# A mixture of experts inside a two-layer decoder: from all experts for all tokens to 15 tiles of sorted tokens

## The chip, the cores and the metric

The kernel runs on one core of a Trainium2 chip. The time is the device time of one execution, in microseconds (us). The engines of the core are named as the profile names them: PE (TensorE, matrix products; PEld is its weight load), DVE (VectorE), ACT (ScalarE), POOL (GpSimd) and SP (SyncE, which here only issues DMAs). PSUM is the memory that PE writes; it has eight banks.

## What is computed

A post-norm decoder of two layers over 32 sequences of 128 tokens with 128 channels. Layer 0: self-attention with 16 heads, cross-attention to 77 context rows, and a mixture of 8 experts of which each token uses 2. Layer 1: linear attention, a sampled cross-attention with 5 places per head, and a spiking feed-forward. After each of the six parts comes x = layernorm(x + part(x)). The part that changes is the mixture of experts:

```python
gates = softmax(xt @ gate_w)                      # (tokens, 8)
top_v, top_i = top_k(gates, 2)
top_v = top_v / sum(top_v)
h = gelu(einsum('nd,edf->enf', xt, fc_w))         # f = 512, every expert for every token
eo = einsum('enf,efd->end', h, proj_w)
out = sum over the two chosen experts of top_v * eo
```

## The kernel before

The 32 sequences are worked on in eight groups of four (B = 4, so 512 tokens a group). The work of a group is cut into a first half, "x" (layer 0: self-attention steps `a1` 0 to 21, cross-attention steps `a2` 0 to 21, gates, expert steps `m`), and a second half, "y" (layer 1). A round of the program runs the x half of group n beside the y half of group n-1; the first round has an x half only, the last a y half only. So there are nine stretches: one x-only round, seven full rounds, one y-only round.

All engines walk one list, ORDER, made by `schedule()` (L136 to L167): the x steps in a row, and behind each x step the y steps that the table `after` names. Every engine issues its instructions in that order and waits on semaphores; nothing is reordered, so an instruction that waits holds back all that stands behind it on its engine. The `mm` helper has the line L459, so most matrix products share it; they are told apart by their tiles.

Of the x half: `attention` runs 16 chunks of four heads for each of the two attentions. For `a1` a chunk is a mask product on POOL (L841), a product of 512 columns on PE, a bias add and a row maximum on DVE (L970, L973), a subtraction on POOL (L868), exp on ACT, four transposes (L503) and four products on PE. For `a2` the maximum and the subtraction are both on DVE (L976, L977).

The experts (`m` steps): for each expert e four products of the weight chunk w3_fc with the whole transposed group xT (128x512, 512 columns), Gelu by ACT (L750) into hT, then 16 products of 128 columns with w3_proj, and four DVE instructions (L1078) that add the result, times the gate weight gw, to ys. All expert weights stay in SBUF. The step `gates` is a chain of small DVE instructions (L1008 to L1034). Four `tab` steps (key and value tables for the y half, DVE L1042 to L1051) stand beside the experts. The step `end` normalizes the sum into xs2, with which the y half of the next round begins (`xT3`).

Of the y half: linear attention (`kv4` to `norm4b`), then `sample_places` in four parts (`place` 0 to 3, DVE L1115 to L1162 on 128x320), which go out to the DRAM tensor u_rows and come back spread over 80 partitions (`hit`, 400 KB per head, ring of 4). Per head the step `head` holds a comparison on DVE (L1268), 60 small products on PE (the gather, tab and hit), two multiplications on DVE (L1175, called weight below) and two additions on POOL (L894). DVE's weight of head h waits for the POOL addition of head h-2. Four `score` and four `mix` steps follow quarters of the heads. Then come `c5T`, `y5`, `norm5`, `xT5`, `h6`, `square`, `y6`, `spikes` and `out`, each of which needs the one before. SP issues the loads of the next group (`xin`) behind the stores of `out`.

## Time and profile before

| | us |
|---|---|
| median of 3 runs | 1969.97 (1965.65 to 1971.04) |
| the profiled execution, own time | 1952.85 |
| its span, first to last instruction | 1951.0 |
| PE busy | 1589.1 (81%) |
| DVE busy | 1406.8 (72%) |
| ACT busy | 668.6 (34%) |
| POOL busy | 641.3 (33%) |
| DMA, all queues | 69.94 MB |

Seven rounds repeat with a period of 228.6 us. A round is read here from the transposes of xin (1111.4 us in the one used below) to the next ones (1340.0). Its stages are called A (from the transposes of xin to the normalized output of self-attention), B (from there to the normalized output of cross-attention) and C (from there to the next transposes of xin: gates and experts). "Idle before" in a row is the time the engine had nothing to do ahead of it, with the instruction that ended the wait.

### The profile page before, as it was taken

The numbers are of one execution on the slowest core, as the hardware profiler recorded it, in microseconds if no ns is written. First come the engines' busy times: TensorE is split into PE (matmuls) and PEld (weight loads), VectorE is DVE, ScalarE is ACT, GpSimd is POOL, SyncE is SP. The second block draws the span as 40 slices with busy tenths as digits, with TensorE's granted clock in tenths as the row PEclk, the third lists the DMA queues.
The fourth block names the chain that finished last, engine by engine and source line by source line (L and its number), as shares of the span: only waits on it lengthen the run. The fifth ranks groups of instructions, "written<-read, shape, count | busy, mean of one in ns | idle before, by whom it ended". The sixth has DMA issues, their size and how long they took to land. (4 is left out here: it accounts for less than half of the span.)

```text
span 1951.0 us, 38505 instructions
## 1 busy us (share of the span) xinstructions
PE 1589.1 (81%) x15488; PEld 1231.8 (63%) x15488; DVE 1406.8 (72%) x3223; ACT 668.6 (34%) x1367; POOL 641.3 (33%) x914
## 2 busy tenths in 40 slices
PE   6779877997879979798798987899787987879353
PEld 4656667666666657676585666766576765767242
DVE  4534878678786778767786687867878677876585
ACT  4433422434233433334333343243423343333100
POOL 7301633034420544106431164304442063410031
PEclk9889978999789978899898998899878997989756
DMA  6000021000310012000220002100031001200040
GB/s 201 1 1 1 1 79 61 1 15 1 96 44 1 15 34 88 18 1 15 61 78 1 15 1 88 52 1 15 15 90 35 1 15 36 86 18 7 0 138 6
DMA packets 27558, 69.94 MB, mean 36 GB/s; under 512 B 3160, under 2 KB 14456, under 8 KB 27000
## 3 DMA queue, kind: packets, MB, share of 16 engines
q1 hardware_dynamic: 27384, 67.49, 11.3%
q8 instruction: 125, 2.05, 0.4%
q14 instruction: 49, 0.40, 0.1%
HBM read 64.73 MB, written 2.75 MB: 35 GB/s over the span
## 5 line engine op out<-in xcount | busy, mean ns | idle before, releaser
L459 PE MATMUL ps<-KM,qT 128*128 128x308 f32 (+1 forms) x512 | 244.0, 569 | 64.3 <-DVE Pq L977 37.2
L459 PE MATMUL ps<-pt,VM 96*128 96x128 f32 (+1 forms) x2048 | 290.5, 290 | 4.1 <-issue 4.1
L459 PEld LDWEIGHTS ps<-pt,VM 96*128 96x128 f32 (+1 forms) x2048 | 268.2, 205 | 7.6 <-issue 5.5
L894 POOL TENSOR_TENSOR scratch<-scratch 128x160 f32<-128x160 f32 x256 | 144.5, 578 | 383.0 <-DVE scratch L1175 382.2
L831 POOL TENSOR_TENSOR vare<-mv,power 128x4 f32<-128x4 f32 x48 | 9.7, 202 | 775.8 <-DVE mv L948 775.8
L459 PE MATMUL ps<-xT,w_fc 128*128 128x512 f32 x512 | 241.9, 611 | 25.2 <-ACT hT L750 25.2
L459 PEld LDWEIGHTS ps<-w_proj,hT 128*128 128x128 f32 x2048 | 235.9, 192 | 16.3 <-issue 16.3
L699 ACT ACTIVATE Pq<-Pq 128x512 f32<-128x512 f32 (+1 forms) x256 | 140.1, 547 | 304.3 <-POOL Pq L868 159.5
L459 PEld LDWEIGHTS ps<-tab,hit 80*128 80x128 bf16 x7680 | 215.0, 98 | 39.8 <-DVE hit L1268 22.5
L459 PE MATMUL ps<-tab,hit 80*128 80x32 bf16 x7680 | 216.6, 180 | 27.6 <-DVE hit L1268 20.3
L459 PE MATMUL ps<-w_proj,hT 128*128 128x128 f32 x2048 | 237.8, 275 | 0.0
L841 POOL TENSOR_TENSOR KM<-kT,early 128x512 f32<-128x512 f32 (+1 forms) x256 | 227.3, 897 | 16.8 <-PE ps L459 10.6
L750 ACT ACTIVATE hT<-ps 128x512 f32<-128x512 f32 x256 | 151.3, 597 | 233.2 <-PE ps L459 233.0
L503 PEld LDWEIGHTS ps<-early,Pq 128*77 128x77 f32 (+1 forms) x1024 | 128.6, 150 | 138.7 <-ACT Pq L699 70.7
L688 ACT COPY pt<-ps 128x512 f32<-128x512 f32 (+1 forms) x256 | 148.4, 580 | 187.2 <-PE ps L503 185.5
L503 PE MATMUL ps<-early,Pq 128*77 128x128 f32 (+1 forms) x1024 | 165.2, 286 | 53.9 <-ACT pt L688 39.3
L868 POOL TENSOR_TENSOR Pq<-Pq,mx 128x512 f32<-128x512 f32 x128 | 139.4, 1089 | 116.9 <-DVE mx L973 116.8
L459 PEld LDWEIGHTS ps<-xT,w_fc 128*128 128x128 f32 x512 | 86.9, 194 | 141.4 <-ACT hT L750 100.9
L459 PEld LDWEIGHTS ps<-KM,qT 128*128 128x128 f32 x512 | 86.7, 206 | 107.2 <-issue 65.3
L1175 DVE TENSOR_TENSOR scratch<-ps,w 128x320 f32<-128x320 f32 x256 | 117.1, 482 | 44.9 <-PE ps L459 44.6
L1078 DVE SCALAR_TENSOR_TENSOR xb<-ps,gw,xb 128x128 f32<-128x128 f32 x224 | 63.0, 344 | 95.0 <-PE ps L459 94.8
L1268 DVE TENSOR_SCALAR hit<-hit,keys 80x2560 bf16<-80x2560 bf16 x128 | 121.5, 949 | 9.0 <-DMA hit<-u_rows 8.9
(158 smaller groups left out, 2156.4 us busy)
## 6 DMA issues: line engine op xcount, KB each, us to landing
hit<-u_rows SPq DMA_DIRECT2D x128, 400.0 KB, 3.5
xin<-in_x_dram SPq DMA_DIRECT2D x8, 256.0 KB, 3.0
w_fc<-in_L_ffn_fc_w_dram SPq DMA_DIRECT2D x1, 2048.0 KB, 17.6
out_dram<-xs SPq DMA_DIRECT2D x16, 128.0 KB, 1.8
late<-in_late_dram SPq DMA_DIRECT2D x1, 1453.0 KB, 11.1
ctxin<-in_ctx_dram SPq DMA_DIRECT2D x8, 154.0 KB
hT<-in_mask_BxS_if_dram SPq DMA_DIRECT2D x1, 1232.0 KB, 13.0
bias<-in_c_bias_dram SPq DMA_DIRECT2D x1, 1024.0 KB, 8.0
```

Of the source, the lines that this page charges most:

```text
L459: return pe.matmul(o, lhsT, rhs, start=start, stop=stop)
L503: m = pe.transpose(ap(("PT", s, k))[0:nk, n * P:(n + 1) * P], Pq[:, k % 4, n, 0:nk], ident[:, :])
L688: act.copy(dst, ap(name) if src is None else src).then_inc(em(name), 1)
L699: act.activation(Pq[:, k % 4, :, 0:nk], Pq[:, k % 4, :, 0:nk], ACT.Exp).then_inc(probs.sem, 1)
L750: act.activation(hT[:, e % 2, c, :], ap(name), ACT.Gelu).then_inc(em(name), 1)
L831: pool.tensor_tensor(vare[:, :], mv[:, :, 1], power[:, 1, :], ALU.add).then_inc(done.sem, 1)
L841: pool.tensor_tensor(KM[:, i % 4, :, 0:nk], spread_rows(kT[:, b * nk:(b + 1) * nk], HC), headmask[:, c * HC:(c + 1) * HC].unsqueeze(2).bro ...
L868: pool.tensor_tensor(Pq[:, k % 4, :, :], Pq[:, k % 4, :, :], mx[:, k % 4, :].unsqueeze(2).broadcast_to([P, HC, P]), ALU.subtract)\
L894: pool.tensor_tensor(kvs[:, h % HH, 2 * p:2 * p + 2, :, :].rearrange("q b n e -> q (b n) e"), gwt[:, k % 4, :, :, 0, :].rearrange("q b n e ...
L1078: m = dve.scalar_tensor_tensor(out=ys[:, b, :], in0=ap(name)[:, b * P:(b + 1) * P], scalar=gw[:, b, e:e + 1], in1=(ys if e else xs)[:, b, ...
L1175: dve.tensor_tensor(gwt[:, k % 4, :, :, :, :].rearrange("q t n s e -> q t (n s) e"), src, bc(w, 2 * E), ALU.mult).then_inc(em(name), 1)
L1268: dve.tensor_scalar(rows, rows, keyrow[0:NR, 0:1], None, ALU.is_equal)\
```

## The change

Each token is now sent only to its two experts. DRAM gets two arrays of 15 x 128 rows, slots_in and slots_out. Tile i < 8 belongs to expert i; the seven tiles behind them belong to whichever experts have more than 128, 256 or 384 tokens, so 15 tiles always hold all 1024 token and expert pairs, and all 15 are always computed.

- `gates` makes the two one-hot choices; a new step `rank` counts on PE (products with a strict triangle and with ones, `earlier`) how many tokens come ahead of each one, and `slots` on DVE turns it into the slot numbers `seat` and the expert numbers of the seven tiles, `expert`.
- `send`: POOL writes the rows xs to slots_in with 8 indirect DMAs (two per sequence). `t0`: SP reads the seven expert numbers out of SBUF into registers, loads weights for three of the seven tiles (w_fc and w_proj of a chosen expert, 256 KB each, into SBUF of tiles that are free then), waits for the sent rows and loads all tiles into rows_in with four DMAs.
- The `m` steps go over tiles: per tile four products of 128 columns, one Gelu, four products of 128 columns. PE transposes the rows of four tiles at a time, ACT copies them. ACT copies the results of four tiles into rows_out (which is KM's memory), and SP stores them to slots_out with two DMAs.
- `fetch` (y half, in `a1` 0 to 3 of the next round): POOL brings back two rows per token with 8 indirect DMAs. `norm3` (y, at `a1` 5): DVE adds the two rows with their shares and makes the moments; `norm3b` normalizes. The x step `end` is empty now.
- The table `after` is rewritten: the y steps from `xT3` to `off` come six chunks later, `place` 1 to 3 move from `a1` into `kv2`, `prep2` and `a2` 0, the heads are split into `hit`, `gat` (PE) and `wgt` (DVE and POOL); 9 gathers stand in `a2` and 7 in `gates`, `rank` and `send`, where 15 and 1 stood.

```diff
+        "gates": [("gat", 9), ("wgt", 8)], "rank": [("hit", 10), ("gat", 10)],
+        "send": [("wgt", 9), ("score", 1), ("hit", 11), ("wgt", 10), ("gat", 11), ("hit", 12), ("wgt", 11), ("mix", 1),
...
-    steps += ["xT2", "gates"] + [("m", i) for i in range(2 * NE + 2)] + ["end"]
+    steps += ["xT2", "gates", "rank", "send", "t0"] + [("m", i) for i in range(NT + 2)] + ["end"]
...
+                elif step == "t0":
+                    sp.wait_ge(expert_ready.sem, expert_ready.at(g, 1))
+                    for j in range(NDYN):
+                        of_tile[j] = sp.value_load(expert[0:1, j:j + 1], min_val=0, max_val=NE - 1)
+                    for j in range(NSLOT):
+                        load_weights(g, j)
+                    sp.wait_ge(sent.sem, sent.at(g, 16 * 2 * B))
+                    by_tile = slots_in.rearrange("(t p) d -> p t d", p=P)
+                    for k, part in (0, (0, 4)), (0, (NE, NE + 4)), (1, (4, NE)), (1, (NE + 4, NT)):
+                        sp.dma_start(rows_in[:, slice(*part), :], by_tile[:, slice(*part), :])\
+                            .then_inc(rows_here[k].sem, 16)
...
+                    for b in range(B):
+                        for k in range(2):
+                            pool.indirect_dma_start(slots_in, bass.IndirectOffsetOnAxis(ap=seat[:, k, b:b + 1], axis=0),
+                                                    xs[:, b, :], None).then_inc(sent.sem, 16)
...
+                for c in range(NF):
+                    m = mm(ap(name)[:, c * P:(c + 1) * P], w[:, c * P:(c + 1) * P], rowsT[:, i * P:(i + 1) * P])
...
+            def weighted_sum(g):
+
+                dve.wait_ge(rows_fetched.sem, rows_fetched.at(g, 16 * 2 * B))
+                for k in range(2):
+                    for b in range(B):
+                        m = dve.scalar_tensor_tensor(out=ys2[:, b, :], in0=fetched[:, k, b, :],
+                                                     scalar=share[:, k, b:b + 1], in1=(ys2 if k else xs)[:, b, :],
+                                                     op0=ALU.mult, op1=ALU.add)
```

PE from the gate products (w_gate) on, before: one gather (tab and hit) stands ahead of them, and the first expert (w_fc with xT) comes right behind.

```order
258 L459 MATMUL ps<-tab,hit 128x32 x60
259 L459 MATMUL ps<-w_gate,xT 128x128 x4
260 L459 MATMUL ps<-xT,w_fc 128x512 x4
261 L459 MATMUL ps<-late,cT 96x256 x2
262 L459 MATMUL ps<-xT,w_fc 128x512 x4
263 L459 MATMUL ps<-w_proj,hT 128x128 x16
```

The same place after the change (picks and earlier are the counting products, moe the token rows, with their transposes at L686; qT now holds weights of a chosen expert).

```order
273 L550 MATMUL ps<-w_gate,xT 128x128 x4
274 L550 MATMUL ps<-tab,hit 128x32 x60
275 L550 MATMUL ps<-picks,earlier 128x32
276 L550 MATMUL ps<-picks,earlier 128x24
277 L550 MATMUL ps<-picks,earlier 128x16
278 L550 MATMUL ps<-picks,earlier 128x8 x5
279 L550 MATMUL ps<-tab,hit 128x32 x360
280 L686 MATMUL ps<-early,moe 128x128 x4
281 L550 MATMUL ps<-moe,w_fc 128x128 x4
282 L550 MATMUL ps<-moe,qT 128x128 x4
283 L550 MATMUL ps<-w_proj,pt 128x128 x4
```

Seven gathers and the counting now stand between the gate products and the first tile.

SP at the end of a round, before: the output is stored and the next group is loaded.

```order
30 L451 DMA out_dram<-xs 128x2x128 [waits layer_norm2_ready]
31 L451 DMA out_dram<-xs 128x2x128
32 L429 DMA xin<-in_x_dram 128x4x128 [waits inputs_used]
33 L430 DMA ctxin<-in_ctx_dram 77x4x128
34 L440 DMA u_rows<-uT 80x512 [waits sample_rows_spread2,sample_rows_spread1,sample_rows_spread3,sample_rows_spread0,bank5_emptied]
```

The same place after:

```order
120 L523 DMA slots_out<-KM 128x2x128 [waits bank3_emptied]
121 L523 DMA slots_out<-KM 128x2x128
122 L542 DMA out_dram<-xs 128x2x128 [waits layer_norm2_ready]
123 L542 DMA out_dram<-xs 128x2x128
124 L523 DMA slots_out<-KM 128x2x128 [waits bank3_emptied]
125 L523 DMA slots_out<-KM 128x128
126 L497 DMA xin<-in_x_dram 128x4x128 [waits inputs_used]
```

The load of xin still stands behind the output's store, and behind the last store of expert rows too.

POOL at the start of a round, before: mask products (KM), values (VM), residual (xb), then subtractions (Pq).

```order
187 L841 TENSOR_TENSOR KM<-kT,early 128x512 [waits bank1_emptied]
188 L841 TENSOR_TENSOR KM<-kT,early 128x512
189 L825 TENSOR_TENSOR VM<-hT,rows 128x8x8 [waits bank3_emptied]
190 L825 TENSOR_TENSOR VM<-hT,rows 128x8x8 x3
191 L814 TENSOR_TENSOR xb<-xin,rows 128x512 [waits layer_norm_ready,bank0_emptied]
192 L841 TENSOR_TENSOR KM<-kT,early 128x512 x2
193 L868 TENSOR_TENSOR Pq<-Pq,mx 128x512 [waits row_maxima_ready]
```

The same place after:

```order
200 L959 TENSOR_TENSOR xb<-xin,rows 128x512 [waits layer_norm_ready,bank0_emptied]
201 L988 TENSOR_TENSOR KM<-kT,early 128x512 [waits expert_rows_stored2]
202 L1042 DMA scratch<-slots_out,seat 128x128 [waits expert_rows_stored2,expert_rows_stored3,expert_rows_stored1,expert_rows_stored0]
203 L1042 DMA scratch<-slots_out,seat 128x128
204 L988 TENSOR_TENSOR KM<-kT,early 128x512 [waits expert_rows_stored3]
205 L1015 TENSOR_TENSOR Pq<-Pq,mx 128x512 [waits row_maxima_ready]
206 L1042 DMA scratch<-slots_out,seat 128x128 x2
207 L988 TENSOR_TENSOR KM<-kT,early 128x512 [waits bank0_written]
208 L1015 TENSOR_TENSOR Pq<-Pq,mx 128x512 [waits row_maxima_ready]
209 L1042 DMA scratch<-slots_out,seat 128x128 x2
```

The fetches stand between the mask products and subtractions of the first chunks.

## Rows read from the trace of the kernel before

**Rows 1.** Busy time by stretch: A, B, C, the round, the first round's C.

```profile
core 0: us, PE busy (x) PEld busy (x) DVE busy (x) ACT busy (x) POOL busy (x), PEclk, DMA share, GB/s
1111.40:1187.60 76.20, 58.64 (x336) 43.39 (x333) 63.62 (x133) 33.41 (x71) 44.29 (x54) 0.93 0.06 15
1187.60:1262.40 74.80, 61.91 (x1138) 54.63 (x1138) 63.13 (x137) 22.94 (x56) 30.20 (x51) 0.90 0.24 77
1262.40:1340.00 77.60, 74.32 (x465) 53.63 (x466) 49.21 (x135) 27.40 (x44) 4.49 (x8) 0.96 0.03 10
1111.40:1340.00 228.60, 194.87 (x1939) 151.66 (x1937) 175.95 (x402) 83.75 (x171) 78.98 (x112) 0.93 0.11 33
119.50:185.80 66.30, 64.05 (x349) 45.07 (x350) 23.38 (x70) 21.10 (x35) 0.00 (x0) 0.96 0.00 1
```

**Rows 2.** PE in time order, stage C: start us, us, engine line op, idle before.

```profile
1034.75 1.81 PE L459 MATMUL ps<-tab,hit 80*128 80x32 bf16 x60
...
1054.25 3.69 PE L459 MATMUL ps<-xT,w_fc 128*128 128x512 f32 x8
...
1058.67 3.74 PE L459 MATMUL ps<-w_proj,hT 128*128 128x128 f32 x32
```

**Rows 3.** DVE in time order, stage C of the same round.

```profile
1032.68 1.11 DVE L955 TENSOR_SCALAR xs<-xb,mv,rs 128x128 f32<-128x128 f32 x4 [1.42 <-POOL rs L833]
...
1038.49 0.19 DVE L1008 COPY Pq<-ps 128x32 f32<-128x32 f32 x1 [1.40 <-PE ps L459]
...
1042.40 0.82 DVE L1184 TENSOR_TENSOR scratch<-scratch,q 128x640 f32<-128x640 f32 x1
...
1045.14 0.87 DVE L1042 SCALAR_TENSOR_TENSOR Pq<-rows,keys,ps 96x256 f32<-96x256 f32 x2 [0.53 <-PE ps L459]
...
1048.41 0.24 DVE L1193 TENSOR_REDUCE scratch<-scratch 128x16 f32<-128x80 f32 x1
...
1050.10 1.48 DVE L1200 TENSOR_REDUCE o<-scratch 128x32 f32<-128x160 f32 x4
```

**Rows 4.** Groups by line: in B (L1268, L1175), in C (the others).

```profile
L1268 DVE TENSOR_SCALAR hit<-hit,keys 80x2560 bf16<-80x2560 bf16 x16 | 15.2, 950 | 0.0
...
L1175 DVE TENSOR_TENSOR scratch<-ps,w 128x320 f32<-128x320 f32 x28 | 12.8, 482 | 4.0 <-PE ps L459 3.9
...
L1078 DVE SCALAR_TENSOR_TENSOR xb<-ps,gw,xb 128x128 f32<-128x128 f32 x24 | 6.8, 344 | 7.1 <-PE ps L459 7.1
...
L1268 DVE TENSOR_SCALAR hit<-hit,keys 80x2560 bf16<-80x2560 bf16 x1 | 0.9, 875 | 0.0
```

**Rows 5.** The last round's end, y half alone: all engines in time order.

```profile
1911.99 1.11 PE L660 MATMUL ps<-early,o 128*128 128x128 f32 x4 [6.93 <-DVE o L1200]
...
1948.25 0.91 SPq L451 DMA_DIRECT2D out_dram<-xs  x2
```

**Rows 6.** SP in time order, end of a round: start us, us of the issue.

```profile
1106.77 0.49 SPq L429 DMA_DIRECT2D xin<-in_x_dram  x1
```

**Rows 7.** DMA issues of the whole span: engine, count, KB each, median us to landing.

```profile
hit<-u_rows SPq DMA_DIRECT2D x128, 400.0 KB, 3.5
xin<-in_x_dram SPq DMA_DIRECT2D x8, 256.0 KB, 3.0
```

**Rows 8.** POOL in time order, start of stage A.

```profile
1115.35 2.04 POOL L841 TENSOR_TENSOR KM<-kT,early 128x512 f32<-128x512 f32 x2
1117.35 1.07 POOL L825 TENSOR_TENSOR VM<-hT,rows 128x64 f32<-128x64 f32 x4
```

**Rows 9.** DVE in time order: places in stage A, then the start of stage B.

```profile
1164.48 1.73 DVE L1115 TENSOR_TENSOR scratch<-scratch 128x320 f32<-128x320 f32 x2
...
1192.79 0.48 DVE L976 TENSOR_REDUCE mx<-ps 128x4 f32<-128x308 f32 x1 [4.36 <-PE ps L459]
```

**Rows 10.** Busy time while the weights load, and at the start of stage B.

```profile
25.00:30.00 5.00, 3.90 (x23) 2.57 (x24) 2.28 (x5) 2.38 (x5) 5.00 (x6) 1.00 1.06 273
1187.60:1200.00 12.40, 10.98 (x195) 7.79 (x196) 7.58 (x14) 2.53 (x5) 6.76 (x11) 0.72 0.39 117
```

More of the change, by code:

```diff
@@ L26 @@
 NF = 4
+NT = 2 * NE - 1
+NDYN = NE - 1
+NSLOT = 3
 NS = 5
@@ L116, in plan_products @@
     banks.product("gate", 3)
-    for i in range(NE * NF):
+    banks.product("rank", 3)
+    for name in ("rows", 0), ("tab", 0), ("rows", 1), ("tab", 1), ("rows", 2), ("rows", 3), ("tab", 2), ("tab", 3):
+        banks.product(name, 0)
+    for i in range(NT):
         banks.product(("h", i), 1 + i % 2)
-    for b in range(B):
-        banks.product(("tab", b), 0)
-    for e in range(NE):
-        banks.product(("expert", e), 3 if e < NE - 1 else 1)
+    for q in range(NQ):
+        banks.product(("expert", q), 3)
     for name, bank in (("xT", 3), 4), (("kv4", 0), 6), (("kv4", 1), 7), ("q4T", 5), (("kvsum", 0), 4), \
@@ L441, in second @@
                     sp.wait_ge(u_stored.sem, u_stored.at(g, 16))
-                elif step[0] == "head" and step[1] < H:
+                elif step[0] == "hit":
                     h = step[1]
@@ new lines, in mixed @@
+            def mixed(g, i):
+                q, n = divmod(i, 4)
+                e, j = divmod(i, 2)
+                name = ("expert", q)
+                if n == 0:
+                    pe.wait_ge(em(name), bank_free(g, name))
+                pe.wait_ge(em(("h", i)), product_read(g, ("h", i)))
+                w = proj_slot[e % NSLOT] if j else w3_proj[:, e, :, :]
+                for c in range(NF):
+                    m = mm(ap(name)[:, n * P:(n + 1) * P], hT[:, i % 2, c * P:(c + 1) * P], w[:, c, :],
+                           start=(c == 0), stop=(c == NF - 1))
+                if i == tiles(q)[-1]:
+                    m.then_inc(wr(name), 1)
```

342 lines of the change are left out of this document (240 added, 102 removed), and 14 rows, old and new, of the table after.

## The prediction

> **What bounds the kernel now.** I read the busy time by stretch first [rows 1]: the period of 228.6 us holds 194.9 us of PE and 176.0 of DVE. Then I ask which engine is full in each stage. A: DVE 63.6 of 76.2 us against PE 58.6. B: DVE 63.1 and PE 61.9 of 74.8, both nearly full. C: PE 74.3 of 77.6, DVE 49.2. So only C is bound by PE alone. The change takes work from PE in C, moves y work between all stages, and puts new chains through POOL, SP and DRAM. The question is what comes late next, so I follow the chains from T0, the end of the normalization that closes B (1032.7 + 1.1 = 1033.8 us [rows 3]).
>
> **PE in C.** Eight matrix products of the trace are four in the program. An expert's first product costs 3.5 us for 4 x 512 columns, its second 3.6 for 16 x 128, so 128 columns cost 0.22 us either way [rows 2]. Before: 8 x 7.1 = 57 us. After: 15 tiles x 8 x 0.22 = 26.8, plus 15 transposes at about 0.11 = 1.7, plus small counting products, 0.5. PE sheds 28 us a round, 8 x 28 = 224 in all. This sum is certain (15 tiles are always computed); whether the round becomes shorter is not.
>
> **DVE.** L1078 leaves C: 32 instructions a round, 8.3 us with their gaps (six groups of four hold 6.8 busy [rows 4]). The weighted sum comes back in A with 8 of them, 2.2. `slots` adds about 20 small instructions at 0.23 (17 of them stand between 1038.5 and 1042.4 [rows 3]), 4 us. So DVE keeps 174 of its 176 us. If its idle time does not shrink from 52.6 us, the period stays. I therefore go through the stages by chains.
>
> **C after the change,** in us from T0. The gate copy came at 4.7 with a gather of 1.8 ahead of it [rows 2, 3]; without it, 2.9. Thirteen links give the choices at 5.9, the weight of head 8 (two of 0.48 [rows 4]) 6.8, twelve links `seat` at 9.6, the tile numbers and the comparison of head 10 (0.88 [rows 4]) 11.6. Then POOL issues 8 indirect DMAs. The trace has none. Bounds for one: 0.49, as SP's issue [rows 6], and 2.5, two and a half of POOL's own 128x512 operations at 1.0 [rows 8]; I take 1.2, nearest to that operation, since POOL has to make the addresses itself. They end at 19.2. DVE meanwhile has 5 comparisons and 7 weights (0.88 to 0.96 each), two scores of 2.1 and a mix of 3.1 [rows 3], 18 us, but the weight of head 11 waits for POOL's addition of head 9, which is queued behind the DMAs and ends at 20.3: a stall of 3. `send` ends on DVE at 32.5; share, mix 2 and score 3 at 38.2; table 0 (3.2 [rows 3]) 41.4; mix 3 44.4.
> Rows arrive earlier and are covered by that: head 11's gather ends at 17.5 and lets SP go; seven register reads, not in the trace (0.1 to 2 each; I take 0.7, a little over an issue), end at 22.5; eight issues at 0.49 at 26.5; 0.5 MB lands after 3.5 [rows 7], or behind 1.57 MB of weights at 273 GB/s [rows 10], at 30. With transposes and copy the tiles start at 31.5 to 33.5. PE needs tiles 0 to 3 and table 0 done (about 9 us) ahead of `c5T`, which waits until 44.4 for mix 3. The cover is 2 to 3 us; with reads of 2 us each it is gone and C grows by 6.
> From `c5T` the y chain is serial. The last round shows it bare: 1912.0 to 1948.25, 36.3 us [rows 5]. Tiles and tables 1 and 2 stand between its links on PE and DVE; I add 4 (2 to 8). `out` is normalized at 84.7. Only then SP stores it (0.9), issues the last two row stores (1.0) and xin (0.5), which lands after 3.0 [rows 5 to 7]: 90.1 against 77.6, **+12.5**. Before, PE had two experts left when `out` was done, and xin was hidden; now PE ends its last tile near 80 and stands still.
> Beside that, every such hole costs clock: after the pause at the start of B the granted clock was 0.72 over 12.4 us [rows 10]. I leave that in the added 4 and in the range.
>
> **A.** POOL is full at its start: until the last fetch it has six mask products, values, residual and three subtractions, 11.4 us [rows 8], from 3.3 on (when kT is there), plus 8 x 1.2: 24.3, landing 1.8 later, 26.1. DVE has done 5 chunks at 1.35 by then and waits at `norm3`, and all later chunks behind it. Its work in A: 63.6 - 11.0 (`place` 1 to 3, 24 instructions of some 0.45 [rows 9]), old and new normalization alike: 52.6. So 26.1 + 45.8 + 11 idle (it had 12.6) = 82.9, **+6.7**. Ends: with 0.49 per fetch +1.1; with 2.5, +17.
>
> **B.** PE loses six gathers at 1.8 and gains one set of transposes: 51.6. DVE loses 6 comparisons, 6 weights, 2 scores and 2 mixes, 21.5, and gains the places, 11.0: 52.6. The places stand ahead of chunk 0, 10 us where DVE idled 4.4 [rows 9]. With the idle that each had (PE 12.9, DVE 11.7 less 4.4) the stage is 64.5 by PE and 60 by DVE; I take 65, **-9.8**.
>
> **Sum.** A round: +6.7 - 9.8 + 12.5 = +9.4, seven of them +66. First round, where the expert stage has no y work: 26 to the first tile, 33 for the tiles and tables, 5 to xin = 64 against 66.3 [rows 1], -2. Last round: it need not wait for xin (-10), but stores, 8 fetches, their landing and the weighted sum are open (+16). Total +70. The profiled execution has a span of 1951 us and a time of 1952.9: 2023 by its own measure. The median of the runs is 1970, 17 above, and gives **2040 us**.
>
> **A rule against this change.** The comparison of a head covers 2560 bf16 elements in 0.88 us, a float32 operation of 320 takes 0.48 [rows 4], and beside POOL's additions its mean in B is 0.95 instead of 0.88. So the two engines disturb each other, and after the change five comparisons run while POOL makes its DMAs.
> The Trainium skill (SBUF — State Buffer, "SBUF: two separate sides") says that GpSimd cannot write the descriptors of its DMAs while such a fast DVE operation holds the shared port. By that rule the 8 sends would last up to 4.4 us longer, which moves C by as much, and the total to 2071. Without it the sum stays at 2040.
>
> **Rivals.**
> 1. *The freed PE time comes through, faster.* For it: PE is what fills C, and DVE had 28 us of idle there. Against it: DVE's total and the bare chain of 36.3 us. It decides by the price of a POOL DMA: at 0.49, A is +1.1; if B follows DVE (60) -14.9; C without the stall and with 2 instead of 4, +7.4. -6.4 a round, -7 at the ends: 1918 us. Chance 0.20.
> 2. *POOL's DMAs are dear,* 2.5 each (the rule above goes this way). They hold the mask products at the start of A and DVE's weight 11 in C: +10.4 in each, +21 a round, +21 at the ends: about 2210 us. Chance 0.12.
> 3. *Even,* gain in B and losses in A and C equal: 1970. Chance 0.06.
> That the change does not do what it says can be left out: the tile loop has fixed length, the products are simply fewer.
>
> **The numbers.** The forecast's own case, slower by this chain (1976 to 2130; its ends are B at 60, the added idle of 2 to 8, reads of up to 2 us) has 0.62. The range 1925 to 2130 leaves out most of rival 2 and the far end of rival 1. A difference of 0.3% is about what a measurement of this kernel can tell from no change. Slower by more than that 0.74, within 0.06, faster 0.20.
>
> **What would show it.** In the new profile: PE busy down by some 220 us in all while DVE's is within 20 of before; C about 90 us from T0 to the transposes of xin, with PE idle for some 10 us just ahead of them, ended by the DMA of xin behind `out`; DVE idle at the weighted sum for several us, ended by the fetches; B near 65. Wrong in the first place if a POOL DMA takes far from 1.2 us, if `c5T` starts well before 44 us after T0, or if rows or weights come late and PE waits for them at the tiles.

## The result: 246 us slower, from stages A and C

The kernel after takes 2215.3 us (median; 2211.7 to 2222.4) against 1969.6 before: ratio 1.126, 95% interval 1.122 to 1.129. The profiled execution has a span of 2211.6 us against 1951.0. So the sign was right and the size was not: +70 us was forecast, and 2215 lies outside the range.

Busy time by stretch of a steady round of the kernel after: A, B, C and the round, as in [rows 1].

```profile
core 0: us, PE busy (x) PEld busy (x) DVE busy (x) ACT busy (x) POOL busy (x), PEclk, DMA share, GB/s
989.87:1083.10 93.23, 66.26 (x330) 46.16 (x330) 54.28 (x116) 32.71 (x70) 52.04 (x62) 0.83 0.02 6
1083.10:1155.50 72.40, 55.46 (x782) 45.77 (x782) 55.92 (x117) 22.68 (x55) 23.02 (x39) 0.83 0.27 76
1155.50:1255.48 99.98, 61.64 (x768) 56.48 (x768) 64.66 (x169) 24.79 (x39) 21.72 (x28) 0.74 0.28 82
989.87:1255.48 265.61, 183.36 (x1880) 148.41 (x1880) 174.86 (x399) 80.18 (x164) 96.78 (x128) 0.80 0.19 54
```

A is 17.0 us longer, B 2.4 shorter, C 22.4 longer; the round is 265.6 instead of 228.6 us. The round of the kernel before that is used here is one of the shortest: the period is not 228.6 us throughout, its six full rounds that can be measured take 228.6 to 232.9 (median 231.8), since B takes 74.8 to 79.0. On average over the six the round grew by 35.3 us. DVE has the forecast work (174.9 us, forecast 174). PE lost only 11.5 busy us a round instead of 28: its granted clock fell from 0.93 to 0.80, and what is left runs slower.

PE in time order in the same round: the transposes that mark the stages (round start, y's first norm used, y's second norm, B, C, y's third norm, next round).

```profile
989.87 1.11 PE L555 MATMUL ps<-early,xin 128*128 128x128 f32 x4 [11.05 <-DMA xin<-in_x_dram]
...
1030.24 0.66 PE L555 MATMUL ps<-early,xs 128*128 128x128 f32 x4 [0.31 <-DVE xs L1120]
...
1064.20 0.66 PE L555 MATMUL ps<-early,xs 128*128 128x128 f32 x4 [0.45 <-DVE xs L1120]
...
1083.16 1.12 PE L555 MATMUL ps<-early,xs 128*128 128x128 f32 x4 [5.32 <-DVE xs L1120]
...
1155.60 1.11 PE L555 MATMUL ps<-early,xs 128*128 128x128 f32 x4 [2.65 <-DVE xs L1120]
...
1219.18 0.66 PE L555 MATMUL ps<-early,xs 128*128 128x128 f32 x4 [2.25 <-DVE xs L1120]
...
1255.48 1.11 PE L555 MATMUL ps<-early,xin 128*128 128x128 f32 x4 [10.54 <-DMA xin<-in_x_dram]
```

These points cut each round in six pieces: A1 (xin to xT3, y's first norm used), A2 (to xT4), A3 (to the start of B), B, C1 (T0 to xT5), C2 (to xin). From here on I give each piece as the median of the third to the seventh round. The same cuts in the kernel before give 7.2, 32.8, 36.3, 75.6, 32.8, 44.7, together 231.8 (B varies between 74.8 and 79.0 there, and by as much in many runs below; a B of 78.4 has a granted clock of 0.86, one of 74.8 has 0.90; which causes which, I did not settle).

DVE in A, in time order: a score's row maximum, the weighted sum in a steady round, and the same line in the last round, when only y is left.

```profile
1278.04 0.69 DVE L1138 TENSOR_REDUCE mx<-Pq 128x4 f32<-128x512 f32 x1
1283.52 4.51 DVE L1239 SCALAR_TENSOR_TENSOR xb<-scratch,share,xs 128x128 f32<-128x128 f32 x4 [4.80 <-DMA scratch<-slots_out,seat]
1288.07 1.14 DVE L1239 SCALAR_TENSOR_TENSOR xb<-scratch,share,xb 128x128 f32<-128x128 f32 x4
...
1339.03 0.95 DVE L1149 RECIPROCAL rden<-pv 128x128 f32<-128x128 f32 x1 [7.65 <-ACT pv L849]
...
2066.69 1.14 DVE L1239 SCALAR_TENSOR_TENSOR xb<-scratch,share,xs 128x128 f32<-128x128 f32 x4 [12.31 <-DMA scratch<-slots_out,seat]
```

POOL: one of the sends of C; then the last fetch and the operations beside the weighted sum.

```profile
1167.38 1.82 POOL L1030 DMA_INDIRECT slots_in<-xs,seat  x1 [0.30 <-issue]
...
1281.10 0.94 POOL L1042 DMA_INDIRECT scratch<-slots_out,seat  x1 [0.31 <-issue]
1282.06 1.05 POOL L988 TENSOR_TENSOR KM<-kT,early 128x512 f32<-128x512 f32 x1
1283.06 1.05 POOL L1015 TENSOR_TENSOR Pq<-Pq,mx 128x512 f32<-128x512 f32 x1
...
1286.06 1.03 POOL L988 TENSOR_TENSOR KM<-kT,early 128x512 f32<-128x512 f32 x1
```

DVE in C (T0 is 1155.5): the gate copy, `seat`, the weight of head 11, the gates' share, mixes 2 and 3.

```profile
1159.49 0.19 DVE L1173 COPY Pq<-ps 128x32 f32<-128x32 f32 x1 [3.95 <-PE ps L550]
...
1165.53 0.17 DVE L1218 TENSOR_SCALAR seat<-Pq 128x8 uint32<-128x8 f32 x1
...
1178.28 0.97 DVE L1371 TENSOR_TENSOR scratch<-ps,w 128x320 f32<-128x320 f32 x2 [5.28 <-POOL scratch L1056]
...
1192.60 0.17 DVE L1230 TENSOR_SCALAR gm<-gm 128x4 f32<-128x4 f32 x1 [1.16 <-ACT gm L876]
...
1196.91 0.24 DVE L1389 TENSOR_REDUCE scratch<-scratch 128x16 f32<-128x80 f32 x1 [3.72 <-ACT scratch L918]
...
1207.21 1.46 DVE L1396 TENSOR_REDUCE o<-scratch 128x32 f32<-128x160 f32 x4
```

SP at the end of C, after `out` (compare [rows 6]):

```profile
1250.47 0.89 SPq L542 DMA_DIRECT2D out_dram<-xs  x2
1251.41 1.02 SPq L523 DMA_DIRECT2D slots_out<-KM  x2
1252.47 0.44 SPq L497 DMA_DIRECT2D xin<-in_x_dram  x1
```

### The profile page after: what moved, and what is told of

Same layout as the page of the kernel before. It is cut to its first block and busy times, and to the rows that moved or that the text cites. A ratio compares the mean times of both kernels' runs of the same rounds, so it can differ in the third digit from the quotient of the medians.

```text
span 2211.6 us, 38261 instructions
## 1 busy us (share of the span) xinstructions
PE 1482.2 (67%) x15032; PEld 1201.2 (54%) x15032; DVE 1395.2 (63%) x3201; ACT 638.0 (29%) x1309; POOL 780.5 (35%) x1042
## 5 line engine op out<-in xcount | busy, mean ns | idle before, releaser
L550 PE MATMUL ps<-KM,qT 128*128 128x308 f32 (+1 forms) x512 | 275.3, 634 | 108.5 <-POOL KM L988 53.2
L1056 POOL TENSOR_TENSOR scratch<-scratch 128x160 f32<-128x160 f32 x256 | 152.2, 611 | 372.2 <-DVE scratch L1371 369.9
L550 PEld LDWEIGHTS ps<-pt,VM 96*128 96x128 f32 (+1 forms) x2048 | 259.7, 199 | 19.7 <-issue 15.4
L594 PE MATMUL ps<-early,Pq 128*77 128x128 f32 (+1 forms) x1024 | 169.4, 292 | 33.8 <-ACT pt L822 18.2
L550 PEld LDWEIGHTS ps<-KM,qT 128*128 128x128 f32 x512 | 94.5, 224 | 178.2 <-POOL KM L988 91.0
L1135 DVE TENSOR_TENSOR Pq<-ps,bias 128x512 f32<-128x512 f32 x128 | 87.2, 681 | 146.9 <-PE ps L550 109.6
L1467 DVE TENSOR_SCALAR hit<-hit,keys 80x2560 bf16<-80x2560 bf16 x128 | 116.4, 909 | 29.6 <-DMA hit<-u_rows 29.3
L1149 DVE RECIPROCAL rden<-pv 128x128 f32<-128x128 f32 x64 | 60.8, 950 | 93.5 <-ACT pv L849 93.5
L555 PE MATMUL ps<-early,xs 128*128 128x128 f32 x160 | 35.0, 356 | 121.5 <-DVE xs L1120 121.5
L1120 DVE TENSOR_SCALAR xs<-xb,mv,rs 128x128 f32<-128x128 f32 x192 | 64.7, 399 | 71.5 <-POOL rs L978 71.2
L886 ACT ACTIVATE pt<-ps 128x512 f32<-128x512 f32 x120 | 71.7, 597 | 126.8 <-PE ps L550 126.6
L822 ACT COPY xT<-ps 128x512 f32<-128x512 f32 x48 | 28.1, 585 | 268.7 <-PE ps L555 268.7
```

The costliest lines, as they stand in the source:

```text
L550: return pe.matmul(o, lhsT, rhs, start=start, stop=stop)
L594: m = pe.transpose(ap(("PT", s, k))[0:nk, n * P:(n + 1) * P], Pq[:, k % 4, n, 0:nk], ident[:, :])
L822: act.copy(dst, ap(name) if src is None else src).then_inc(em(name), 1)
L886: act.activation(hT[:, i % 2, :], ap(name), ACT.Gelu).then_inc(em(name), 1)
L1056: pool.tensor_tensor(kvs[:, h % HH, 2 * p:2 * p + 2, :, :].rearrange("q b n e -> q (b n) e"), gwt[:, k % 4, :, :, 0, :].rearrange("q b n e ...
L1120: m = dve.tensor_scalar(dst[:, b, :], src[:, b, :], mv[:, b, 0:1], rs[:, b:b + 1], ALU.subtract, ALU.mult)
```

## Experiments

Every run starts from the kernel after, except before_shift. fetch_plain, send_plain, send_plain_late, static and static_sp leave out part of the routing: they move and multiply as many rows, but not the chosen ones. The pieces are in us; the last column is the round.

| run | median us | ratio to before (95%) | A1 | A2 | A3 | B | C1 | C2 | round |
|---|---|---|---|---|---|---|---|---|---|
| after | 2215.3 | 1.126 (1.122 to 1.129) | 40.7 | 34.0 | 19.0 | 72.6 | 61.6 | 36.8 | 265.7 |
| x_early | 2186.4 | 1.113 (1.109 to 1.117) | 41.0 | 34.0 | 19.0 | 72.9 | 61.6 | 33.8 | 263.9 |
| x_early_stores | 2188.8 | 1.112 (1.108 to 1.116) | 40.7 | 33.9 | 19.0 | 73.5 | 63.2 | 32.2 | 263.1 |
| x_early_tab3 | 2172.8 | 1.107 (1.103 to 1.112) | 44.2 | 34.0 | 19.0 | 72.9 | 63.4 | 27.2 | 260.4 |
| warm | 2224.4 | 1.132 (1.128 to 1.135) | 38.3 | 34.0 | 20.3 | 73.5 | 61.8 | 39.2 | 268.9 |
| fetch_plain | 2153.1 | 1.093 (1.088 to 1.098) | 30.1 | 34.1 | 19.0 | 76.9 | 62.3 | 38.2 | 259.9 |
| fetch_hole | 2198.2 | 1.117 (1.111 to 1.124) | 36.0 | 34.0 | 19.0 | 76.5 | 64.3 | 36.5 | 265.6 |
| send_plain | 2239.8 | 1.139 (1.135 to 1.143) | 40.7 | 33.9 | 19.0 | 72.9 | 65.2 | 36.8 | 272.3 |
| send_plain_late | 2246.4 | 1.144 (1.137 to 1.150) | 40.8 | 34.0 | 19.0 | 72.8 | 67.0 | 36.8 | 270.3 |
| mix_first | 2212.3 | 1.125 (1.118 to 1.131) | 40.6 | 33.9 | 19.0 | 72.9 | 60.8 | 38.1 | 265.0 |
| untangle | 2172.3 | 1.105 (1.101 to 1.109) | 40.7 | 34.0 | 19.0 | 73.0 | 54.4 | 38.7 | 259.9 |
| heads_early | 2259.7 | 1.149 (1.143 to 1.156) | 40.9 | 34.0 | 19.0 | 86.3 | 57.3 | 36.5 | 273.9 |
| before_shift | 2000.8 | 1.019 (1.014 to 1.023) | 22.1 | 33.6 | 19.0 | 86.2 | 32.8 | 44.7 | 238.4 |
| untangle_x | 2129.3 | 1.084 (1.079 to 1.089) | 39.6 | 33.9 | 19.0 | 75.2 | 54.4 | 33.2 | 255.5 |
| packed | 2068.7 | 1.055 (1.049 to 1.060) | 35.7 | 34.5 | 23.0 | 65.0 | 54.3 | 33.2 | 245.9 |
| packed_rows | 2094.5 | 1.064 (1.062 to 1.066) | 41.3 | 34.6 | 23.0 | 65.2 | 59.6 | 25.6 | 249.2 |
| tail | 2139.6 | 1.087 (1.083 to 1.092) | 41.8 | 34.5 | 23.0 | 65.2 | 62.2 | 28.8 | 255.9 |
| static | 2308.2 | 1.173 (1.170 to 1.175) | 46.0 | 34.5 | 23.0 | 65.2 | 81.6 | 29.6 | 279.9 |
| static_sp | 2210.8 | 1.123 (1.121 to 1.125) | 46.0 | 34.5 | 23.0 | 65.2 | 69.0 | 27.5 | 266.9 |

### The hole at the round's start

x_early: in SP's program,

```
-                if step == "load":
+                if (step == "load" and g is START) or (step == ("m", 10) and g[1] + 1 < G):
+                    if step != "load":
+                        g = (g[0], g[1] + 1)
```

> Only SP's program changes: the load of the next group's xin is issued at tile 10 of the expert stage, some 30 us ahead of its place behind the two output stores. Theory 1 (the hole at the round's start is a cost of its own: PE stands 10.5 us until xin lands, behind `out` and the last row stores): the transposes of xin follow the last tile at once, the round loses 8 to 11 us, seven rounds 56 to 77, so about 2140 to 2160 us instead of 2215. Theory 2 (the y chain closes the round: the rows can be fetched only when SP has stored the last of them behind `out`, so the weighted sum stays where it is and PE's new start only waits later): the 10 us come back as idle time ahead of the weighted sum, 2200 or more. Either way POOL will stand at its first fetch for the row stores.

It gained 29 us, and the trace shows that the hole was still there. PE, and below it DVE, in that run:

```profile
1229.65 1.05 PE L552 MATMUL ps<-w_proj,pt 128*128 128x128 f32 x8
1237.13 1.09 PE L557 MATMUL ps<-early,xin 128*128 128x128 f32 x4 [6.43 <-DVE Pq L1253]
```

```profile
1235.09 1.11 DVE L1122 TENSOR_SCALAR xs<-xb,mv,rs 128x128 f32<-128x128 f32 x4 [1.40 <-POOL rs L980]
1236.12 0.87 DVE L1253 SCALAR_TENSOR_TENSOR Pq<-rows,keys,ps 96x256 f32<-96x256 f32 x2
```

PE now waited for table 3, whose product sits in the bank of xin's transposes, and which DVE reads only behind `out`. So neither theory had been tried. Storing the last rows ahead of the output (in SP's order `("y", "out")` behind `("x", ("m", NT + 1))`) added nothing:

> As the run with the early load of xin, and SP issues the last two row stores ahead of the two output stores instead of behind them. Theory 1 (what ends last at the round's start is POOL's fetches, held by the row stores): 3 to 5 us less a round than with the early load alone, 20 to 35 in all. Theory 2 (the fetches are held by POOL's own work, not by the row stores): within 1 us a round of it, under 7 in all.

x_early_tab3 moves that table: `-("m", 14): [("tab", 3)],` `+("m", 12): [("tab", 3)],`.

> The early load of xin again, and table 3 goes ahead of `out` (at tile 12 instead of 14). In the run with the early load alone PE waited 6.4 us for table 3, which DVE makes behind `out`, before it could write the bank of xin's transposes: so the hole was still there, only ended by something else. Theory 1 (the hole is the cost): now it is gone, PE starts within 1 us of its last tile, and xT5 to xin falls from 36.3 (32.2 with the early load) to 26 to 28; DVE starts the first chunk as soon as `out` is done; 2140 to 2160 us. Theory 2 (the weighted sum is held by the last row stores and POOL's fetches, and these by the y chain's end): xin to xT3 grows by what is won, 2175 to 2190.

C2 fell to 27.2, as theory 1 has it, but A1 grew by 3.5, as theory 2 has it, and the run gained 43 us where 55 to 75 were expected: 9.6 us a round won at the hole, a third given back at the weighted sum, and in some rounds C1 longer by 2. The trace shows how A1 grew: PE starts the new round before the y chain has ended, `out` is stored 10.4 us behind the transposes of xin, and POOL begins its fetches 14.4 us behind them instead of 10.9.

warm asks whether the slow clock behind the holes is a cost: a product of `ident` with 512 columns of `bias1`, whose result is overwritten, 6, 8 and 4 times ahead of PE's waits.

> Nothing is moved; PE makes products whose result is overwritten (6 of 128x512 f32 ahead of its wait for xin, 8 ahead of its wait for the first norm of x, 4 ahead of the second), in time in which it stands still. Theory 1 (the holes cost clock: behind each the granted clock is 0.50 to 0.74, and projections take 3.8 us instead of 1.9): transposes of xin to those of the linear attention 40.7 to 37 to 39, B 2 to 4 less, in all 4 to 6 us a round, 2175 to 2190 us. Theory 2 (chains on DVE, POOL and DMAs set these stretches, PE's speed behind the hole is hidden): within 1 us a round, 2208 to 2222.

The granted clock of A rose from 0.83 to between 0.87 and 0.91 and A1 fell by 2.4, but the added products ended after xin had landed and C2 grew by 2.4 and A3 by 1.3. Nothing was won, and B did not get shorter although its clock rose from 0.83 to 0.87. So as far as these products raised it in A and B, the low clock accounts for 2.4 us. In C the clock hardly moved (0.74 to 0.76 without the added products, 0.76 to 0.78 with them, 0.96 in the kernel before), so what it costs there stays open.

### POOL and the fetches

fetch_plain: `-pool.indirect_dma_start(fetched[:, k, b, :], None, slots_out, ...)` and, on SP, `+sp.dma_start(fetched[:, k, b, :], slots_out[at:at + P, :])`.

> The 8 indirect DMAs of a round's fetch leave POOL; SP issues 8 plain loads of the same 64 KB from fixed rows of `slots_out` instead (so the rows that are summed are not those of the tokens; the work is the same otherwise). Theory 1 (stage A grew by the fetches in POOL's queue: 9.7 us of issue between its mask products, the wait of 4.8 us at the weighted sum and the 3.4 us by which its first four instructions are long beside POOL): 8 to 11 us a round less, about 2140 to 2160 us in all. Theory 2 (A grew because its y steps stand 6 chunks later, and by the slow clock behind the hole): at most 3 us a round less, 2195 or more.

A1 is 10.6 us shorter; 62 us gained, the most of any single change. Theory 1 held in A and for the whole, but not for the round: B is 4.3 longer and the round only 5.8 shorter, and 18 of the 62 us come behind the last xin (406.3 against 424.7). The sum itself stayed slow, so it was not the DMAs that held it. DVE and POOL in that run:

```profile
1504.78 4.24 DVE L1242 SCALAR_TENSOR_TENSOR xb<-scratch,share,xs 128x128 f32<-128x128 f32 x4
1509.05 1.80 DVE L1242 SCALAR_TENSOR_TENSOR xb<-scratch,share,xb 128x128 f32<-128x128 f32 x4
```

```profile
1504.67 1.05 POOL L996 TENSOR_TENSOR KM<-kT,early 128x512 f32<-128x512 f32 x1
1505.68 1.10 POOL L1023 TENSOR_TENSOR Pq<-Pq,mx 128x512 f32<-128x512 f32 x1
1506.74 1.09 POOL L996 TENSOR_TENSOR KM<-kT,early 128x512 f32<-128x512 f32 x1
1507.79 1.08 POOL L1023 TENSOR_TENSOR Pq<-Pq,mx 128x512 f32<-128x512 f32 x1
```

fetch_hole leaves them on POOL at another place: `"load": [("fetch", 0), ("fetch", 1)], "prep1": [("fetch", 2)], ("a1", 0): [("fetch", 3)]`.

> The fetches move from behind chunks 0 to 3 of the first attention to the start of the round (two heads of it ahead of the transposes of xin, one behind the first mask products, one behind chunk 0), where POOL stands idle; the norm that uses them stays behind chunk 5, and nothing else moves. Theory 1 (A grew by the fetches' place in POOL's queue): transposes of xin to those of the linear attention fall from 40.7 to 31 to 34 us, nearly as with plain loads, the whole to 2150 to 2170. Theory 2 (they hold the first mask products instead, as the last rows land only when xin does): 37 or more, 2195 or more.

A1 lost 4.7, between the two theories; B is up to 5 longer in most rounds and C1 3 to 4 in half of them, and 17 us were left of the run's time.

### The sends and the queues of C

send_plain: 8 plain stores on SP in place of POOL's indirect ones, at the step `send`; send_plain_late has them at `t0`.

> The 8 indirect DMAs of a round's send leave POOL; SP issues 8 plain stores of the same 64 KB to fixed rows of `slots_in` instead (so the tiles hold other rows than those chosen; the work is the same otherwise). Theory 1 (the send is on the path by DVE's wait for POOL's addition at head 11, 5.3 us): C loses 4 to 6 us, the whole 28 to 42, about 2175 to 2187. Theory 2 (the weights of the heads are held by other things too, hits and gathers, so another wait takes its place): under 2 us a round, 2200 or more. Rows come earlier either way, and tiles with them, but `c5T` waits for mix 3 and not for tiles.

> As the run with plain stores in place of the send, but SP issues them behind all its loads of the heads' sample rows (just ahead of the reads of the tiles' experts). In the run before, SP stood at the plain stores until `seat` and could not fetch the rows of heads 11 to 14 ahead; that mixed a new wait with the removed one. Theory 1 (the 8 indirect DMAs on POOL are on the path by DVE's wait at head 11): T0 to the transposes ahead of the spiking layer falls from 61.5 to 64 us to 56 to 59, the whole to 2175 to 2190 us. Theory 2 (covered by other waits of the heads' chain): 2205 or more.

Both were slower. In the second DVE no longer waits at head 11, but the rows land later, and the waits show where the stall went (total us, times, longest). Waits of PE, DVE in the stretch around C:

```profile
PE ps L693 <- DMA moe<-slots_in: 8.5, 1, 8.5
...
DVE gm L1233 <- ACT gm L883: 8.4, 1, 8.4
...
DVE scratch L1392 <- ACT scratch L925: 3.7, 1, 3.7
```

ACT copies the first rows ahead of the gates' exponential, so DVE's chain of heads hangs on the rows by ACT's queue. mix_first asks what the stall is worth alone (`-("wgt", 11), ("mix", 1)` `+("mix", 1), ("wgt", 11)`):

> Only the order on DVE (and the exponential on ACT) in the send: mix 1, which waits for nothing from POOL, goes ahead of the weight of head 11, which waits 5.3 us for POOL's addition behind the indirect DMAs. Theory 1 (the stall is on the path): the 3.5 us of mix 1 fill it, and each of eight rounds is 3 to 3.5 shorter, about 2187 to 2192 us. Theory 2 (what follows waits for hits and gathers anyway): within 5 us of 2215.

Theory 2 (the 3 us by which the median is lower are within the spread of the runs). Mix 1 cut the wait at head 11 from 5.3 to 2.6 us, and of these 2.7, in most rounds 1.9 came back as waits for ACT: 1.4 for the gates' exponential, where most rounds of the kernel after have none, and 3.7 instead of 3.2 for that of mix 2. `c5T` came 0.7 earlier.

The wait for ACT is made of more than the copy. ACT in the kernel after, ahead of the exponential of mix 2 (L886 is the Gelu, L918 the exponential):

```profile
1192.59 1.28 ACT L886 ACT_TABLE_LOAD   x1
1194.63 0.60 ACT L886 ACTIVATE pt<-ps 128x512 f32<-128x512 f32 x1 [0.76 <-PE ps L550]
1195.24 1.28 ACT L918 ACT_TABLE_LOAD   x1
```

An ACT_TABLE_LOAD of 1.28 us stands at each change between Gelu and exponential: 5 in C1 and 45 in the run here, 31 in the kernel before. They make up 2.0 of the 3.7 us for which DVE waits here. untangle shortens the wait for POOL and takes those for ACT away. Its exponentials stand ahead of the first Gelu, mix 1 ahead of the weight of head 11, and the y steps two tiles earlier:

```
-    "t0": ["gate_exp", "gate_shares"], ...
+    "rank": ["gate_exp"], "t0": ["gate_shares"], ...
-    ("m", 0): [("mix", 2), ("score", 3)], ("m", 1): [("mix", 3)], ("m", 3): ["c5T"],
+    "send": [..., ("score", 2), ("mix", 2), ("gat", 15), ("wgt", 15), ("score", 3), ("mix", 3)], ("m", 1): ["c5T"],
```

> Mix 1 ahead of the weight of head 11; mixes 2 and 3 and score 3 ahead of the first tile instead of behind tiles 0 and 1; the exponential of the gates on ACT behind `rank`, ahead of the copy of the first rows; the y steps behind them two tiles earlier. In the kernel after, DVE waits 1.2 us for the gates' exponential and 3.7 for that of mix 2, both queued on ACT behind the copy of the rows and a Gelu. Theory 1 (C is set by DVE's serial chain to `c5T`, with POOL's and ACT's queues in it): `c5T` comes 7 to 9 us earlier, T0 to xT5 falls from 61.5 to 53 to 56, the whole 2150 to 2170 us. Theory 2 (the rows' chain, seat, 8 sends, store, reads, load, 35 us behind T0, stands ahead of everything on PE, since PE takes the first tile before `c5T`): xT5 loses 4 at most and what is won comes back as waits on the tiles; 2190 or more.

C1 fell by 7.2, and 43 us were gained, at the edge of theory 1. `c5T` starts 46.0 us behind T0 instead of 51.1 (medians), although tile 0 now starts at 40.1 instead of 34.9; the other 2 us lie behind `c5T`. One table load is left in C1, 17 in the run. So the waits for ACT count once the one for POOL shrinks with them; how much of it is the table loads, the copy or the earlier place of the y steps was not separated.

### B, and the order by itself

heads_early puts `("a2", 6): head(2), ("a2", 7): head(3), ("a2", 8): head(4), ...` up to head 13 into B.

> Heads stand closer in the second attention (12 comparisons, 12 weights, scores 0 and 1, mixes 0 and 1 in it, instead of 9, 7, 1 and 1), so that four heads, one score and one mix fewer are left behind T0. Theory 1 (C grew because this serial DVE work was moved from B, where DVE has 16.5 us of idle time, to behind T0, where it stands ahead of `c5T`): C loses 12 to 16 us, B grows by 5 to 8, the round is 6 to 9 shorter, the whole 2150 to 2170 us. Theory 2 (B is full: PE and DVE in turn; what leaves C comes back in B): 2205 or more.

It was 44 us slower: C1 lost 4.3 and B grew by 13.7. B of this run and, of before_shift, A and B:

```profile
1104.60:1191.00 86.40, 67.33 (x1022) 57.41 (x1022) 68.32 (x141) 23.04 (x56) 27.92 (x47) 0.76 0.28 78
```

```profile
896.70:971.40 74.70, 56.20 (x333) 40.84 (x331) 51.38 (x112) 32.65 (x70) 43.48 (x54) 0.96 0.00 1
971.40:1057.80 86.40, 65.89 (x1143) 56.36 (x1144) 75.99 (x158) 23.23 (x57) 29.92 (x51) 0.84 0.26 79
```

DVE's work in B grew by 12.4 us (55.9 to 68.3) and B by about as much. The idle time of 16.5 us is no reserve: it is made of waits between links (7.8 for gathers, 2.5 for sample rows, 2.4 for the output of a chunk, 1.4 for POOL's part of a norm, the rest short). What leaves C gives 4, as C1 has the rows' chain beside it: DVE, with less to do, now waits some 6.7 us for the gates' exponential behind the copy of the rows.

before_shift is the kernel before with the y steps of the kernel after (`("a1", 7): ["xT3"]` ... `("a2", 0): [("place", 3)]`, the 16 heads behind them in B):

> The kernel before, all eight experts for all rows, with only the order of the y steps changed: in the first attention they stand 6 chunks later, as in the kernel after, places 1 to 3 stand around the start of the second, and the 16 heads closer behind them, so that the expert stage is as it was. Theory 1 (the later order itself costs: y steps in the tail of A where no chunk covers them, places ahead of chunk 0 of B, as DVE is the serial resource): A and B together grow by 15 to 22 us a round, 2075 to 2125 us against 1968. Theory 2 (the machinery of rows costs, not the order; the y steps have the same neighbours only later): under 6 us a round, below 2010.

33 us slower: below theory 2's 2010, by 6.6 us a round where it has under 6. The split is clear: A is 74.7 (before 76.3, no loss from standing 6 chunks later), B 86 (before 74.8 to 79.0, with DVE's work up from 63 to 76), C unchanged. So the 17 us in A belong to the rows' machinery, the hole ahead of xin included, and not to the order. A1 is 22.1 here, 30.1 with plain fetches, 40.7 after: 10.6 for the fetches as POOL's DMAs, and 8.0 for the sum and its norm, which stood in C before, and the start behind the hole, which were not separated.

### Together

> The early load of xin, table 3 at tile 12, and the order of the send with mixes and scores ahead of tile 0, together. Alone they gave 43 us each. Theory 1 (two separate costs of C): they add up, 2125 to 2140 us. Theory 2 (both shorten only the way to the fetches, and with a y chain that ends before the tiles do, the last row stores and fetches decide): 2155 or more.

The two gains of 43 add up to 86, as in theory 1. packed adds earlier fetches, norm and places (`"prep1": [("fetch", 0), ("fetch", 1)], ("a1", 0): [("fetch", 2), ("fetch", 3)], ("a1", 3): ["norm3"]`, all that follows in A two chunks earlier, places in A's tail):

> The run before with the fetches behind the first mask products and chunk 0 (two and two), the norm that uses them behind chunk 3 instead of 5, all further y steps of the first attention two chunks earlier, places 0 to 3 in its tail and the heads where they were. Theory 1 (the y chain sets the round, and what is taken from its waits in A and from DVE at the start of B shortens it one for one): xin to xT3 37 to 39 instead of 44, B 62 to 66 instead of 72.5, the whole 2010 to 2060 us. Theory 2 (DVE's total with its chain ends, or POOL in the first chunks, is what is left): the fetches in a row push chunks 1 to 3 back by what the norm gains, B keeps 70 or more, 2100 or more.

2068.7 us, 9 above the range of theory 1: B is 65.0, with the places out of it. This is the fastest version found, 147 us better than the kernel after and still 5.5% slower than before. In it PE stands 7 us ahead of tile 0, since the copy of the rows now waits on ACT behind mix 3. PE in that run:

```profile
1354.92 1.12 PE L691 MATMUL ps<-early,moe 128*128 128x128 f32 x4 [1.27 <-DMA moe<-slots_in]
1363.08 2.07 PE L555 MATMUL ps<-moe,w_fc 128*128 128x128 f32 x8 [7.04 <-ACT moe L827]
```

packed_rows puts mix 3 behind that copy and the y steps back to their tiles; tail also takes spikes 2 to 4 and `out` into the next round's start (`"load": [("spikes", 2), ("spikes", 3), ("spikes", 4)], "prep1": ["out"]`).

> The packed order with mix 3 behind the copy of the first rows on ACT (in the packed run that copy stood behind the exponential of mix 3, and PE idle for 7 us between the rows' transposes and tile 0), and the y steps at the tiles where the kernel after has them. Theory 1 (tiles bound the end of C): up to 5 us a round less, about 2035 us. Theory 2 (the y chain ends C): c5T two tiles later on PE costs what the earlier tiles give, 2060 to 2080.

> On top of the packed order: the last links of the y chain (spikes 2 to 4 and `out`) stand at the start of the next round, where DVE waits for the first scores, with the y steps ahead of them spread over more tiles, and mix 3 behind the copy of the first rows on ACT instead of ahead of it (in the packed run PE stood 7 us between the transposes of the first rows and tile 0). Theory 1 (the y chain closes the round): C falls from 87.5 to 74 to 80 us and A grows by 0 to 4, a round near 236 to 240, the whole 1995 to 2030 us. Theory 2 (the rows' chain, 33 us from T0 to tile 0, and 15 tiles with their transposes and tables, some 45, fill C by themselves): C 82 or more, the whole 2045 or more.

Both lost (26 and 71 us against packed), packed_rows beyond both theories and tail as theory 2 has it. In packed_rows C did get shorter, 85.2 against 87.5, but A1 grew by 5.6. SP and POOL at the start of a round there (the transposes of xin are at 1172.49):

```profile
1182.90 0.89 SPq L547 DMA_DIRECT2D out_dram<-xs  x2
1183.83 1.03 SPq L528 DMA_DIRECT2D slots_out<-KM  x2
```

```profile
1186.88 1.05 POOL L1047 DMA_INDIRECT scratch<-slots_out,seat  x1 [2.55 <-DMA slots_out<-KM]
```

The tiles end earlier and the y chain later, so `out` is stored 10.4 us behind the transposes. POOL's part of its norm holds the mask products behind it, and the last row stores behind `out` hold the fetches, which start at 14.4 instead of 8.8. It is the price of x_early_tab3 again. In tail C is 91.0 and A1 grew by 6.1, with `out` stored 16.1 us into the round.

static and static_sp take routing out (no sends and reads; `-e = bass.ds(of_tile[j], 1)` `+e = slice(j, j + 1)`; rows from the input), heads between tiles 0 to 5; in static_sp SP loads the heads' rows first.

> The packed order with the rows' chain of the expert stage taken out: no sends, no register reads, tile j takes fixed experts, and its rows are loaded from the input x in memory as soon as the slots are counted (so the tiles hold other rows than those chosen; the number of loads, tiles and products is the same). The heads' steps then stand between the tiles 0 to 5 instead of ahead of tile 0. Theory 1 (what fills C is the latency from the choice of experts to the first tile, in which PE has only gathers to do): C falls from 87.5 to 70 to 78 us, the round to 228 to 236, the whole 1935 to 2000 us. Theory 2 (C is filled by DVE's heads and the y chain behind them, whatever the tiles do): C 84 or more, 2045 or more.

> As `static` (no sends, no register reads, fixed experts and rows of the input for the tiles, heads between tiles 0 to 5), but SP fetches the sample rows of heads 11 to 15 ahead of the tiles' loads, and the tiles' rows ahead of their weights; in `static` DVE stood 20 us a round at two of these loads. Theory 1 (the latency from the choice to the first tile fills C): C 70 to 78 us against the packed order's 87.5, the whole 1935 to 2000 us. Theory 2 (C is filled by DVE's heads and the y chain behind them, with their waits for PE, whatever the tiles do): C 84 or more, 2045 or more.

In static DVE waited for the heads' rows behind the tiles' loads in SP's queue. DVE in that run:

```profile
1199.36 0.88 DVE L1466 TENSOR_SCALAR hit<-hit,keys 80x2560 bf16<-80x2560 bf16 x1 [9.12 <-DMA hit<-u_rows]
...
1224.81 0.88 DVE L1466 TENSOR_SCALAR hit<-hit,keys 80x2560 bf16<-80x2560 bf16 x1 [11.14 <-DMA hit<-u_rows]
```

With that mended C is still 96.5 us, although tile 0 starts 22 us behind T0 instead of 40. DVE then waits some 8 us for the exponential of mix 1 in ACT's queue, now again between Gelus, and 7 table loads stand in C1. So taking the latency to the first tile away does not shorten C while heads and tiles alternate on in-order engines. How short C gets with another order of the two was not tried, so what routing alone costs in C stays open.

## Why the prediction was right in sign and wrong in size

Right: DVE's total; an indirect DMA at 1.2 us (measured 0.95 plus 0.30 to the next for a fetch, 1.19 plus 0.30 for a send); a register read at 0.7 (0.55 from one to the next); the bare chain plus its tiles, 40.3 us from `c5T` to the store (41.7); PE's 10 us hole ahead of xin; DVE's wait for the fetches (4.8 us, the sum at 27.8 instead of 26.1). The time is that of rival 2 (2210) by luck: its mechanism, 2.5 us for each of POOL's DMAs, is false. The rival with the freed PE time fell: it needed PE as the bound of the round.

What failed, term by term, for the round read above. The common fault is in the waits: DVE's idle time was carried over from the kernel before, and the queue of ACT was not followed at all.

- **A, +17.0 for +6.7.** The step "26.1 + 45.8 + 11 idle". Behind the start of the sum DVE has 47.4 us of work (54.3 less five chunks at 1.37) and 18.0 idle: 27.8 + 47.4 + 18.0 = 93.2. The start was mis-sized by 1.7, the work by 1.6 net, with 3.4 for the sum beside POOL in it; the idle time, carried over from before, by 7.0. With the y chain later, DVE ends its last chunk (in the next round, whose rows are shown) at 1326.5, and the y steps in PE's queue (xT4, q5, `off`) then stand between the last products of the chunks: 7.65 us idle in a row.
- **B, -2.4 for -9.8.** The step "with the idle that each had". DVE has 55.9 us of work (52.6 forecast) and 16.5 idle (7.3 assumed); I had taken idle time as something that stays or shrinks. Half of the extra work is the places, priced at some 0.45 an instruction: beside POOL's mask products at the start of B they are slower (last section). heads_early shows that B follows DVE's work about one for one, and packed that 65 needed the places elsewhere.
- **C, +22.4 for +12.5.** `c5T` could start at 53.2 instead of 44.4. The gate copy came 1.1 later (transposes and gates at a granted clock of 0.50, 1.2 GHz, behind the wait for the norm), the sends took 11.6 instead of 9.6 and the stall 5.3 instead of 3, which together put DVE 2.5 behind at head 11 and 3.4 at the end of `send`. Two waits of DVE for ACT, 1.2 and 3.7, were not in the sum at all: I had followed POOL's queue and not ACT's. They are the largest part of the 8.8. In four of the six rounds the first is missing, the second is 3.2, and `c5T` starts at 51.1. From `c5T` on, the links took 1.4 more than forecast.
- **The ends.** The first round is 2 us longer (forecast 2 shorter), and the stretch from the last xin to the end 46 (424.7 against 378.4), one round's average growth and 11 on top (forecast 6).
- **PE's busy time**, -107 us for -220, a sum that was called certain: the products are gone, but the granted clock is 0.785 over the run against 0.898, and the prices in the sum were read where it was 0.96.

**The rule on the port.** The eight sends took 11.6 us, 1.5 more than eight at the fetches' pitch of 1.26, and the long ones (1.82, 1.47, 1.29) lie beside DVE's comparisons and weights; the three behind them, with DVE idle, take 0.96 each. The Trainium skill (SBUF — State Buffer, "SBUF: two separate sides") says that GpSimd cannot write descriptors while a fast DVE operation holds the shared port: the trace agrees in kind, with 1.5 us where 4.4 were the bound, and mix_first, which shortened the stall at head 11 by 2.7 us, won 0.7 of it at `c5T`.

## To carry to other kernels

Where two in-order chains are interleaved, the work taken off the fullest engine may be worth nothing by itself, as it was here; ask what the new chain (choice, send, store, load, fetch back) waits for on every engine's queue, ACT's and SP's included, and count idle time between links as part of the chain, not as room. A removed stall pays only when the next chain behind it is shorter: remove them together (mix_first 3 us, within the spread; untangle, with ACT's waits gone and its y steps earlier, 43). See which functions alternate in ACT's queue. And when one half of a round is made to start earlier, see where the other half's end now lies (x_early_tab3, packed_rows). Price work moved into a stage that DVE bounds at its full length.
